# Flamingo block, two gated layers, one core: another order of work at the end of the second attention and at the start

### What is the reference?

```python
x = x + tanh(g_xattn[0]) * attention0(layernorm(x), ctx, ctx)
x = x + tanh(g_ffn[0])   * experts0(layernorm(x))
# second attention: 16 heads of 8 features
q = (layernorm(x) @ Wq.T + bq); k = (ctx @ Wk.T + bk); v = (ctx @ Wv.T + bv)
attn = softmax(q @ k^T / sqrt(8))
x = x + tanh(g_xattn[1]) * ((attn @ v) @ Wo.T + bo)
# second mixture: 8 routed experts, best two, and 2 shared ones
logits = layernorm(x) @ router_w + router_b
x = x + tanh(g_ffn[1]) * (sum of two gated experts + shared experts)
```

### What does the change do?

In the second attention VectorE's first residual of the first half goes ahead of `shift1(7)`, and `normalise1(4)` goes from before `shift1(7)` to after the statistics; GpSimd's `rstd_of(3, 0)` goes ahead of its part of `normalise1(4)`. On TensorE the transposes stand between `values_of(6)` and `sums_of(6)`, and the logits stand ahead of `values_of(7)`. ScalarE's list is unchanged there. At the start ScalarE and VectorE each split the context ahead of the first part of the weights.

```diff
--- before.py
+++ after.py
@@ -454,7 +454,7 @@
             add_bias(2, 0)
             rstd_of(2, 1)
             hooks = {0: [lambda: add_bias(2, 1)], 4: [lambda: split_f1(0), lambda: split_f1(1)],
-                     5: [lambda: split_f1(2), lambda: split_f1(3)], 7: [lambda: rstd_of(3, 0)]}
+                     5: [lambda: split_f1(2), lambda: split_f1(3)], 6: [lambda: rstd_of(3, 0)]}
             for b in range(B):
                 for hook in hooks.get(b, ()):
                     hook()
@@ -619,8 +619,8 @@
                 ins.then_inc(pairs_done, 1)
 
             act.dma_start(ctx_f[:, half(0)], ctxT[:, half(0)]).then_inc(in_ctx[0], 16)
+            split_ctx(0)
             split_w0(0, 0)
-            split_ctx(0)
             split_w0(0, 1)
             keys0(0, 0)
             keys0(0, 1)
@@ -1045,8 +1045,8 @@
             max1(2, 0)
             queries1(1)
             max1(2, 1)
-            mid = {7: [lambda: residual(1, 0, 0), lambda: residual(1, 0, 1),
-                       lambda: stats_after(3, 0), lambda: normed(3, 0)]}
+            mid = {6: [lambda: residual(1, 0, 0)],
+                   7: [lambda: residual(1, 0, 1), lambda: stats_after(3, 0), lambda: normalise1(4), lambda: normed(3, 0)]}
             for b in range(2, B):
                 shift1(b)
                 if b + 1 < B:
@@ -1054,7 +1054,8 @@
                     max1(b + 1, 1)
                 for hook in mid.get(b, ()):
                     hook()
-                normalise1(b - 2)
+                if b != 6:
+                    normalise1(b - 2)
             normalise1(B - 2)
             xnT_lo_copy(3, 0)
             route_two(0)
@@ -1503,10 +1504,11 @@
                 sums_of(b - 2)
                 turned1(b, 0)
                 turned1(b, 1)
-            outputs1(B - 2)
+            values_of(B - 2)
             xn_transposes(3, 0)
+            sums_of(B - 2)
+            logits(1, 0)
             values_of(B - 1)
-            logits(1, 0)
             sums_of(B - 1)
             hidden1(0)
             hidden1(1)
```

### What did one profiled run look like?

One profiled execution on the slowest core, in us unless ns is written; L12 is line 12 of the kernel. 1 busy time (PEld: TensorE's weight loads), 2 busy tenths in 40 slices (PEclk: granted clock), 3 DMA queues, 4 the chain that ended last, 5 costly groups with the idle time before them and its releaser, 6 DMA issues.

```text
span 262.2 us, 7193 instructions
## 1 busy us (share of the span) xinstructions
PE 247.7 (94%) x2915; PEld 208.0 (79%) x2915; DVE 186.1 (71%) x489; ACT 119.4 (46%) x207; POOL 73.7 (28%) x93
## 2 busy tenths in 40 slices
PE   8989999999999998999999999999699998999994
PEld 2558887888998787888999998988476887787883
DVE  1647997977365987899347687445878796888863
ACT  2666555655451554424134454634437766523220
POOL 3354585536352732331001023000300332201100
PEclk9999999999999999999999999999979999999999
DMA  7669100040000000059590000340000000000011
GB/s 205 195 166 325 30 1 4 2 122 4 0 2 2 1 2 2 0 192 329 169 382 27 0 2 0 122 160 1 2 0 2 5 2 2 4 1 0 2 40 40
DMA packets 13233, 16.75 MB, mean 64 GB/s; under 512 B 2065, under 2 KB 10641, under 8 KB 13073
## 3 DMA queue, kind: packets, MB, share of 16 engines
q1 hardware_dynamic: 13056, 16.03, 19.2%
q10 hardware_dynamic: 144, 0.26, 0.5%
HBM read 12.62 MB, written 3.67 MB: 62 GB/s over the span
## 4 chain that ended last, share of the span: by engine, by line
PE 69%; DVE 17%; POOL 5%; issue 5%; ACT 2%; DVEq 0%; POOLq 0%
PE OC L1248 11%; PE MB L1201 6%; PE TP L1171 5%; PE SP L1162 5%; PE MB L1091 4%; PE OC L1184 3%; DVE S_sb L759 3%; PE MB L1092 3%; PE MB L1093 3%; PE SP L1098 3%; PE MB L1338 3%; POOL S_sb L415 2%; DVE xn L718 2%; PE SP L1091 2%; PE SP L1093 2%
## 5 line engine op out<-in xcount | busy, mean ns | idle before, releaser
L415 POOL TENSOR_TENSOR S_sb<-S_sb,nmax 128x512 f32<-128x512 f32 x32 | 33.2, 1039 | 51.3 <-DVE nmax L768 51.3
L897 DVE SCALAR_TENSOR_TENSOR x_sb<-OC,gate,x_sb 128x128 f32<-128x128 f32 x64 | 18.0, 343 | 20.8 <-PE OC L1248 20.8
L1248 PEld LDWEIGHTS OC<-f_w,hid 128*128 128x128 f32 x256 | 30.9, 192 | 1.4
L1248 PE MATMUL OC<-f_w,hid 128*128 128x128 f32 x256 | 31.4, 276 | 0.0
L759 DVE TENSOR_TENSOR S_sb<-SP,maskb 128x512 f32<-128x512 f32 x32 | 21.9, 685 | 11.2 <-PE SP L1162 11.0
L539 ACT ACTIVATE PT<-TP 128x512 f32<-128x512 f32 x32 | 19.0, 595 | 9.4 <-PE TP L1171 9.2
L1171 PE MATMUL TP<-id_sb,S_sb 128*128 128x128 f32 x128 | 19.7, 277 | 3.5 <-POOL S_sb L415 3.4
L768 DVE TENSOR_REDUCE nmax<-S_sb 128x4 f32<-128x512 f32 x32 | 22.0, 686 | 1.1
L1171 PEld LDWEIGHTS TP<-id_sb,S_sb 128*128 128x128 f32 x128 | 14.6, 141 | 7.6 <-POOL S_sb L415 6.7
L385 POOL TENSOR_SCALAR var_eps<-mv 128x4 f32<-128x4 f32 x8 | 1.9, 239 | 64.3 <-DVE mv L711 64.3
L523 ACT ACTIVATE arena_f<-MB 128x512 f32<-128x512 f32 x16 | 9.6, 598 | 21.5 <-PE MB L1093 21.0
(11 more groups left out here) (220 smaller groups left out, 589.7 us busy)
## 6 DMA issues: line engine op xcount, KB each, us to landing
k_dram<-f_r SPq DMA_DIRECT2D x4, 512.0 KB, 10.2
arena_f<-in_zeros SPq DMA_DIRECT2D x1, 2048.0 KB, 9.0
arena_r<-k_dram SPq DMA_DIRECT2D x1, 2048.0 KB, 8.6
w_raw<-in_w SPq DMA_DIRECT2D x4, 384.0 KB, 3.9
ew_raw<-in_f0w SPq DMA_DIRECT2D x1, 1024.0 KB, 6.5
f_w<-in_f0w SPq DMA_DIRECT2D x1, 1024.0 KB, 10.5
arena_r<-q_dram SPq DMA_DIRECT2D x2, 512.0 KB, 4.4
ew_raw<-in_f1w SPq DMA_DIRECT2D x1, 640.0 KB, 10.9
```

Source lines behind the costliest of these rows:

```text
L415: g.tensor_tensor(S_sb[:, b], S_sb[:, b], nmax[:, b].unsqueeze(2).to_broadcast([P, H4, P]), ALU.add).then_inc(shifted, 1)
L897: ins = v.scalar_tensor_tensor(x_sb[:, b, :], OC[:, n % 2, batch(t)], gate0[:, b, e:e + 1], x_sb[:, b, :], ALU.mult, ALU.add)
L1248: ins = mm(OC[:, n % 2, batch(t)], hid[:, n % 2, c, batch(t)], f0_w2[:, e, c, :], start=(c == 0), stop=(c == 1))
```

### What were the times without the change?

| | before |
|---|---|
| time, median of 2 runs | 263.95 us (263.86 to 264.04) |
| the profiled execution's own time | 264.04 us |
| its span in the trace | 262.2 us |
| PE (TensorE matmul) busy | 247.7 us, 94% |
| DVE (VectorE) busy | 186.1 us, 71% |
| ACT (ScalarE) busy | 119.4 us, 46% |
| POOL (GpSimd) busy | 73.7 us, 28% |
| chain that ended last, by engine | PE 69%, DVE 17%, POOL 5%, issue 5%, ACT 2% |

### Did it help?

Slower: a run takes 0.51% more time than it did.

| | before | after |
|---|---|---|
| time, median of executions on the same chip | 263.78 us (42 runs) | 264.99 us (43 runs) |
| ratio | | 1.0051, 95% interval 1.0033 to 1.0069 |
| span of the profiled execution | 262.2 us | 263.1 us |
| mean granted TensorE clock in it | 0.993 | 0.992 |

The change makes the kernel slower by half a per cent: 1.2 us between the medians, 1.3 us by the ratio (0.51% of 263.78), with an interval of 0.9 to 1.8 us.

A forecast was written before the change was run, and what follows sets the result against it. From 224.60 us on the prediction took TensorE's own list, without a gap, as the bound. Its sum was 263.95 + 1.3 - 0.1 = 265.1 us, 8 times in 10 between 263.9 and 265.7.

The forecast's parts named there:

- 1.3 us for the end of the attention: End of the second attention: the loss entered in the forecast's sum, from a hidden layer 1.4 us later, perhaps 1.1.
- The earlier residual brings the transposes 1.0 us forward.: Second attention, first half: residual ahead of the eighth shift ends 1.10 us idle; transposes near 222.9 instead of 223.97 us.
- The flat copy of the transposed block starts near 225.0 us on ScalarE: ScalarE, after the transposes: flat copy waits behind the copy of sums 6, starting near 225.0 instead of 224.64 us.
- The hidden layer starts 1.4 us later: TensorE after the second attention: 0.4 us from the late flat copy plus 1.0 from last values running bare; perhaps 1.1.
- TensorE's list behind it absorbs nothing.: TensorE from the hidden layer on: no idle time that would absorb the 1.4 us delay.
- The start gains 0 to 0.2 us.: Kernel start: context's low part ready 0.3 us sooner, but clock-keeping matmuls hold TensorE until 8.37 us; 0 to 0.2 gained.
- The way to the other side: End of attention: copy of sums 6 doesn't delay the flat copy, last values hide elsewhere; kernel takes 262.9 us.

### Why was the prediction right?

The forecast was 265.1 us, slower by 1.2; measured were 264.99 and 263.78 before. The cause that it named is the one that the runs show: **the new order on TensorE at the end of the second attention makes the loss. It puts the row sums of sequence 6 behind the transposes, while ScalarE's list, which is unchanged, still copies these sums out before it copies the transposed block, and it leaves the last values with nothing to hide behind.** With TensorE's order alone put back, the rest of the change made the kernel faster than before, 262.61 against 263.70 us (ratio 0.9953, 0.9919 to 0.9986). With TensorE's order alone changed it was slower, 265.11 us (ratio 1.0069, 1.0028 to 1.0110). In the traces the new order costs 1.94 us at the start of the hidden layer, and the rest of the change wins 0.86 us of it back.

That the total came within 0.1 us is in part luck. The sum had 1.3 us for the end of the attention, and the trace shows 0.9 at the end of the span. The measured 1.2 us also depends on how the executions divide between different granted clocks. At a mean granted clock of 0.998 or more the kernel after took 263.1 us (median of 11 executions) and the kernel before 262.4 (15, from runs made beside the experiments); at 0.992 to 0.994 they took 265.0 (22) and 264.15 (16). Like with like the loss is 0.6 to 0.8 us. The kernel after also had a quarter of its executions (11) at 0.987, the kernel before 4 of 35 below 0.99.

- *The earlier residual brings the transposes 1.0 us forward.* Right in kind, a little large: counted from the first output projection they start at 6.79 instead of 7.66 us, 0.87 earlier. The second projection's 1.10 us of idle time is gone, and it starts 1.06 us sooner after the first. About 0.2 us of that went to the normalisation, which took 1.33 us instead of 1.14 beside GpSimd's division.
- *The flat copy of the transposed block starts near 225.0 us on ScalarE, behind the copy of outputs 6, although its data are there earlier.* It started at 225.05, against 224.64 before. That ScalarE's list is what holds it was tested: with the two copies of the transposed block ahead of the copy of outputs 6, the flat copy followed the transposes at once, and the hidden layer came 1.08 us earlier, exactly where it was before the change.
- *The hidden layer starts 1.4 us later: 0.4 for the late flat copy and 1.0 for the last values, which no longer run while that copy is awaited; perhaps 1.1.* It started 1.08 us later, so the first figure was too large. Both terms were a little over. The logits came 0.24 us later and not 0.4: before the change they stood behind the last values on TensorE until 225.54 us, though the flat copy had ended at 225.24. And the way from the logits' start to the hidden layer grew by 0.84 us (2.00 to 2.84) and not by 1.01, as a block of 32 matmuls followed by another takes 0.90 us from start to start (226.69 to 227.59), while its row in the chain says 1.01.
- *TensorE's list behind it absorbs nothing.* Nearly so: of 1.08 us at the hidden layer 0.9 arrive at the end of the span. About 0.1 us is made up in one block of 8 matmuls, for a reason not followed.
- *The start gains 0 to 0.2 us.* The size held: counted from the landing of x the first scores begin 0.1 to 0.2 us sooner. With that part alone changed the time showed nothing (ratio 1.0012, 0.9972 to 1.0052). The reason given holds only in part. It was that the context's low part is ready some 0.3 us sooner, but that the clock-keeping matmuls hold TensorE until 8.37 us whatever the order. In the kernel before with only TensorE's order changed they were over by about 7.1 us, and the first keys still waited for the context's low part until 8.15 us. With the context first and x also at 4.97 us that part was ready at 6.83 instead of 8.01 us, 1.2 us sooner and not 0.3, and the keys began at 7.49, behind the weights' low part (7.43). In that trace the 0.66 us won shrinks to 0.2 because GpSimd's reciprocal root then runs beside VectorE's split and takes 1.33 instead of 1.04 us, and the normalisation waits for it. In another trace with the context first, those matmuls did hold TensorE: they ran until 8.45 us, the keys began at 8.10, and only 0.1 us was left.
- *The way to the other side, 262.9 us if the copy of outputs 6 didn't hold the flat copy back and the last values hid elsewhere.* With TensorE's order put back both are so, and the kernel takes 262.61 us; with the flat copy freed alone it took 263.70. So the moved residual is a gain that the moved sums and logits give away.

### What carries over to other kernels?

When work is reordered on one engine, walk the lists of the engines that consume it: a list that keeps its order turns a result that is now late into a wait for everything behind it, even for data that have long been ready. Work that fills an idle stretch on a busy engine has a worth of its own, so moving it behind the event that was waited for costs its whole length unless another stretch is really idle there, and more if others wait for its result: here the row sums, a block of 1.08 us, cost 1.57 us when moved alone, as 0.50 us of waiting for their copy came on top. And test the parts of a change one by one: here a gain of 0.9 us and a loss of 1.9 us stood in one diff.

### What did the runs show of the hardware?

**A dip of the granted clock in some executions.** Windows of the kernel before, and of the kernel before with TensorE's order alone changed, which does the same work up to here (stretch, its length, busy us and instructions of PE, PEld, DVE, ACT, POOL, then granted clock, DMA share, GB/s):

```profile
189.00:190.00 1.00, 0.59 (x10) 0.34 (x9) 0.69 (x2) 0.60 (x1) 0.70 (x1) 1.00 0.00 0
190.00:194.00 4.00, 3.89 (x59) 2.89 (x61) 3.40 (x5) 0.69 (x1) 0.00 (x0) 0.61 0.00 0
...
```

```profile
189.00:190.00 1.00, 0.58 (x10) 0.39 (x13) 0.70 (x2) 0.60 (x1) 0.65 (x1) 1.00 0.00 0
190.00:194.00 4.00, 3.86 (x99) 3.02 (x95) 3.88 (x5) 1.07 (x2) 0.00 (x0) 1.00 0.00 0
...
```

In the first execution the granted clock is 0.61 on average over 4 us, and 0.50 (1.2 GHz) from 192 to 194 us, after a stretch from 186 to 190 us in which TensorE was busy 2.1 of 4 us. In the second it stays at 1.00 (2.4 GHz) after the same stretch (2.1 of 4), and the first output projection comes at 214.68 instead of 216.31 us, 1.6 us earlier with x landing at the same time. By an estimate from these rows the dip accounts for that: 4 us at 0.61 lack 1.6 us of full clock. It is more than the effect studied, and the 42 times of the kernel before fall in groups about as far apart, around 262.4 and 263.9 us, with six from 265.0 to 267.3. So spans of single executions were not subtracted.

**VectorE and GpSimd delay each other.** GpSimd's two steps to the reciprocal root, at the start, first in the kernel before, then in the kernel after:

```profile
...
6.35 0.23 POOL L385 TENSOR_SCALAR var_eps<-mv 128x4 f32<-128x4 f32 x1 [3.93 <-DVE mv L711]
...
6.66 1.04 POOL L386 TENSOR_TENSOR rstd<-var_eps,neg_half 128x4 f32<-128x4 f32 x1
6.70 0.70 DVE L739 TENSOR_TENSOR arena_r<-w_raw,arena_r 128x512 fp32r<-128x512 f32 x1 [0.44 <-ACT arena_r L479]
...
```

```profile
...
6.56 0.66 DVE L733 TENSOR_TENSOR ctxT_lo<-ctx_f,ctxT_hi 128x512 fp32r<-128x512 f32 x1
6.73 0.57 POOL L385 TENSOR_SCALAR var_eps<-mv 128x4 f32<-128x4 f32 x1 [4.31 <-DVE mv L711]
7.13 0.68 DVE L739 TENSOR_TENSOR arena_r<-w_raw,arena_r 128x512 fp32r<-128x512 f32 x1
7.39 1.33 POOL L386 TENSOR_TENSOR rstd<-var_eps,neg_half 128x4 f32<-128x4 f32 x1
...
```

Where VectorE's splits were already running (from 6.56 and 7.13 us), the addition of four columns took 0.57 instead of 0.23 us and ended 0.08 us after the split, and the root took 1.33 instead of 1.04. Where GpSimd began first (6.66 against 6.70 us), it took its usual 1.04. The other way round, VectorE's first normalisation beside GpSimd's division (221.53 to 221.99 us in the kernel after) took 0.54 us, the three others 0.34. The Trainium skill, "SBUF — State Buffer", section "Who interferes with whom", says that a VectorE instruction with two SBUF inputs contends with a GpSimd instruction that reads SBUF, and that the order of issue decides who is blocked. The traces agree that the two delay each other, and GpSimd was slowed only where VectorE had begun first. The same section calls the shared port pair "an exclusive lock". The durations here don't show a full block of VectorE: the normalisation lost 0.2 us, though the division ran 0.40 us beyond its start, and the split that began 0.04 us behind the root (at 6.70 us) took 0.70 us beside it, where the same split took 0.68 in the kernel after. For this kernel the measured durations decide.
